# Packing a column block with the first weight, and spreading row parameters by products with ones

**Profiler page.** One profiled execution on the slowest core, in us unless ns is written; L12 is line 12 of the kernel. 1 busy time (PEld: TensorE's weight loads), 2 busy tenths in 40 slices (PEclk: granted clock), 3 DMA queues, 4 the chain that ended last, 5 costly groups with the idle time before them and its releaser, 6 DMA issues.

```text
span 149.9 us, 2721 instructions; the slowest of 8 cores (147.3 to 149.9 us)
## 1 busy us (share of the span) xinstructions
PE 120.1 (80%) x922; PEld 86.2 (58%) x922; DVE 103.9 (69%) x298; ACT 79.1 (53%) x137; POOL 55.4 (37%) x102
## 2 busy tenths in 40 slices
PE   7702999999999998688866489999989999984500
PEld 7301888789778898265846355556555757533300
DVE  0004325975998877959795827899899789888682
ACT  3003113255443998325664499878699787822200
POOL 7991000003000633058353043040133462778673
PEclk9995556999999999999999999999999999999855
DMA  4379960000000000000545000077000000010011
GB/s 88 97 238 297 340 198 20 4 2 0 0 0 4 0 0 2 0 0 16 161 108 143 3 4 0 2 207 215 7 0 0 0 4 0 0 57 18 0 37 35
DMA packets 6511, 8.65 MB, mean 58 GB/s; under 512 B 864, under 2 KB 5344, under 8 KB 6240
## 3 DMA queue, kind: packets, MB, share of 16 engines
q1 hardware_dynamic: 5744, 7.54, 16.8%
q0 software_dynamic: 192, 0.52, 1.2%
q10 hardware_dynamic: 560, 0.40, 1.1%
HBM read 4.79 MB, written 0.52 MB: 35 GB/s over the span
## 4 chain that ended last, share of the span: by engine, by line
DVE 16%; PE 14%; POOL 9%; issue 8%; DMA 3%; ACT 3%; SPq 1%; POOLq 1%; DVEq 0%
PE sc L1612 5%; DVE probs L1185 5%; PE side L1625 4%; POOL rstd L512 4%; DMA Ks<-att 3%; DVE stat L1130 3%; ACT probs L720 2%; POOL var L507 2%; PE sc L1610 2%; DVE y1n L1141 2%; DVE mv L1134 1%; PE side L1579 1%; DVE attn L1163 1%; PE side L1432 1%; DVE low L1017 1%
## 5 line engine op out<-in xcount | busy, mean ns | idle before, releaser
L1612 PE MATMUL sc<-Qs,Ks 99*128 99x256 bf16 x128 | 23.3, 274 | 0.7 <-ACT probs L720 0.4
L1185 DVE TENSOR_TENSOR probs<-sc,neg_heads 128x1024 f32<-128x1024 f32 x18 | 21.4, 1219 | 2.8 <-PE sc L1612 2.7
L720 ACT ACTIVATE probs<-probs 128x1024 f32<-128x1024 f32 x18 | 18.8, 1056 | 3.7 <-DVE probs L1185 3.6
L1625 PE MATMUL side<-probs,v 128*32 128x256 f32 x256 | 17.1, 385 | 0.2 <-ACT probs L720 0.2
L1610 PE MATMUL sc<-neg_heads,ident_bf 128*128 128x256 bf16 x56 | 13.1, 274 | 3.8 <-DMA Ks<-att 3.4
L1612 PEld LDWEIGHTS sc<-Qs,Ks 99*128 99x128 bf16 x128 | 11.6, 98 | 6.8 <-DVE probs L1185 2.2
L720 ACT ACTIVATE probs<-sc 128x1024 f32<-128x1024 f32 x14 | 13.7, 1016 | 3.0 <-PE sc L1612 3.0
L512 POOL TENSOR_TENSOR rstd<-var,minus_half 128x1 f32<-128x1 f32 (+2 forms) x20 | 13.4, 671 | 1.6
L457 POOL TENSOR_TENSOR pos<-pos,neg 128x512 f32<-128x512 f32 x3 | 4.0, 1317 | 25.4 <-ACT neg L652 25.4
L1512 PE MATMUL side<-h,att 128*128 128x257 f32 x56 | 12.9, 381 | 0.0
L507 POOL TENSOR_SCALAR var<-mv 128x1 f32<-128x1 f32 (+2 forms) x20 | 4.9, 247 | 21.1 <-DVE mv L1134 20.7
(11 more groups left out here) (195 smaller groups left out, 261.5 us busy)
## 6 DMA issues: line engine op xcount, KB each, us to landing
Ks<-att SPq DMA_DIRECT2D x10, 128.0 KB, 2.4
Qs<-att SPq DMA_DIRECT2D x10, 128.0 KB, 3.4
probs<-in_adj_cols_dram SPq DMA_DIRECT2D x1, 1024.0 KB, 13.9
probs<-in_adj_rows_dram SPq DMA_DIRECT2D x1, 1024.0 KB, 16.6
xT<-in_x_cols_dram SPq DMA_DIRECT2D x2, 256.0 KB, 7.7
x_nat<-in_x_dram SPq DMA_DIRECT2D x2, 256.0 KB, 12.1
probs<-in_attention_rows_dram SPq DMA_DIRECT2D x1, 384.0 KB, 9.1
rows_b<-in_rows_dram SPq DMA_DIRECT2D x1, 320.0 KB, 13.4
```

What stands on the lines that cost most here:

```text
L720: nc.scalar.activation(probs[:, u % 2, e, :], src, ACT.Exp, scale=SCALE).then_inc(S["probs_ready"][s], 1)
L1185: nc.vector.tensor_tensor(probs[:, u % 2, e, :].rearrange("p (j i) -> p j i", i=HN), keys_of(sc[k % 2][:, :, :]), neg_heads[:, :, h * HN:( ...
L1612: last = nc.tensor.matmul(dst[:, j, :], Ks[s][:, g * GH + e, j * P:(j + 1) * P], Qs[s][:, g * GH + e, queries], start=not on_tensor(s, k), ...
L1625: last = nc.tensor.matmul(side(f"acc_{u}", s)[e * STRIP:(e + 1) * STRIP, 0:HN], v[s][:, j, g, e, :], probs[:, u % 2, e, j * HN:(j + 1) * H ...
```

**Timings so far.**

| what | value |
|---|---|
| time, median of 3 | 150.39 us (150.08 to 150.77) |
| span of the profiled execution, slowest core | 149.9 us |
| spans of the 8 cores | 147.3 to 149.9 us |
| PE busy | 120.1 us (80%) |
| DVE busy | 103.9 us (69%) |
| ACT busy | 79.1 us (53%) |
| POOL busy | 55.4 us (37%) |
| bytes moved by DMA | 8.65 MB, mean 58 GB/s |

**Task.**

```python
# x: 16 samples x 512 nodes x 128; adj: 512 x 512
def L0(x, adj):
    out = relu(x @ mlp1_w + mlp1_b)              # 128 -> 256, mlp1_b is a column per output
    out = elu(gat(relu(out), None, W_fc, a_fc)) + out
    out = relu(out @ mlp2_w + mlp2_b)
    out = elu(gat(relu(out), adj, W_hand, a_hand)) + out
    return relu(out)

def gat(inp, mask, W, a):
    h = inp @ W
    f1, f2 = h @ a[:F], h @ a[F:]                # as columns: inp @ (W @ a[:F]), inp @ (W @ a[F:])
    e = leaky_relu(f1[:, :, None] + f2[:, None, :])
    if mask is not None: e = where(mask > 0, e, NEG_INF)
    return elu(softmax(e) @ h)

def L1(x, adj):                                  # masked attention of 8 heads, feed-forward
    x = layernorm(x + heads(x, adj), ln1_g, ln1_b)
    return layernorm(x + relu(x @ w1 + b1) @ w2 + b2, ln2_g, ln2_b)

x = layernorm(x + L0(x, adj));  return layernorm(x + L1(x, adj))
```

**Patch.** The six columns are laid behind the 256 columns of the first weight on the host, and one load brings both. The attention vectors and the five parameter rows are laid into one row of 1,408 numbers, loaded into one partition. TensorE multiplies it by a row of ones, which gives every partition a copy in PSUM: `a_fc` (512 columns) right after the two first products, the rest (512 + 256 + 128 columns) after `hidden1(1, 1)`. `prepare_fc` reads `a_fc` from PSUM; ScalarE copies the rest into SBUF in three copies.

```diff
-        W1 = sb("W1", [P, H])
-        cols = sb("cols", [P, HC + 4])
+        W1 = sb("W1", [P, H + HC + 4])
+        cols = W1[:, H:]
+        ones_row = sb("ones_row", [1, P])
...
+        row_in = probs[0:1, 0, 2:4, :].rearrange("p a c -> p (a c)")[:, 2 * C:2 * C + ROW_PARAMS]
+        wa_tmp = probs[:, 0, 1, 2 * P:2 * P + H]
+        a_fc_b = side("a_fc", 0)
+        a_hand_b = probs[:, 0, 2, 0:2 * C]
...
-            def load_attention_rows():
-                sp.dma_start(a_rows_b, rows_of_attention).then_inc(a_loaded, 16)
+            def load_rows():
+
+                sp.dma_start(row_in[:, :], row_params.rearrange("(o n) -> o n", o=1)).then_inc(rows_loaded, 16)
...
             def load_hand():
 
-                sp.dma_start(rows_b[:, :], rows_of_params).then_inc(hand_loaded, 16)
                 sp.dma_start(Wh[:, 2:2 + C], W_hand).then_inc(hand_loaded, 16)
...
             load_xT(0)
-            load_attention_rows()
+            load_rows()
             load_xT(1)
...
             def load_first():
-                act.dma_start(W1[:, :], mlp1_w).then_inc(W1_loaded, 16)
+                act.dma_start(W1[:, :], mlp1_wc).then_inc(W1_loaded, 16)
                 act.dma_start(Wfc[:, :, 2:2 + H], W_fc.rearrange("(k p) n -> p k n", p=P)).then_inc(Wfc_loaded, 16)
-                act.dma_start(cols[:, :], columns).then_inc(cols_loaded, 16)
 
             def load_tables():
                 act.wait_ge(dve_const_set, 2)
                 nc.scalar.activation(warm[:, :], zero_b[:, :], ACT.Exp)
-                act.wait_ge(cols_loaded, 16)
+                act.wait_ge(W1_loaded, 16)
...
+            def keep_rows():
+
+                act.wait_ge(rows_spread, 4)
+                nc.scalar.copy(rows_b[:, 0:4 * C], side("rows", 0)).then_inc(spread_kept, 1)
+                nc.scalar.copy(rows_b[:, 4 * C:5 * C], side("a_hand", 0)[:, 2 * C:3 * C]).then_inc(spread_kept, 1)
+                nc.scalar.copy(a_hand_b, side("a_hand", 0)[:, 0:2 * C]).then_inc(spread_kept, 1)
...
             relu_out1(1, 1)
+            keep_rows()
             positive1(0, 0)
...
             def prepare_fc():
-                dve.wait_ge(a_loaded, 16)
+                dve.wait_ge(rows_spread, 1)
                 dve.wait_ge(Wfc_loaded, 16)
...
             def prepare_hand():
                 dve.wait_ge(hand_loaded, W_HAND)
+                dve.wait_ge(spread_kept, ROWS_KEPT)
...
+            def spread_row(dst, lo, hi):
+
+                return nc.tensor.matmul(dst, ones_row[:, :], row_in[:, lo:hi], start=True, stop=True)
+
+            def spread_attention():
+                pe.wait_ge(warm_set, 2)
+                pe.wait_ge(rows_loaded, 16)
+                spread_row(side("a_fc", 0), 0, 2 * H).then_inc(rows_spread, 1)
+
+            def spread_params():
+                spread_row(side("rows", 0), A_ALL, A_ALL + 4 * C).then_inc(rows_spread, 1)
+                spread_row(side("a_hand", 0)[:, 0:2 * C], 2 * H, A_ALL).then_inc(rows_spread, 1)
+                spread_row(side("a_hand", 0)[:, 2 * C:3 * C], A_ALL + 4 * C, A_ALL + 5 * C
+                           ).then_inc(rows_spread, 1)
...
             hidden1(0, 0)
             hidden1(0, 1)
+            spread_attention()
             released("out1_ready", 0, 2, 1)
             hidden1(1, 0)
...
             hidden1(1, 1)
+            spread_params()
             released("h1_copied", 0, 4, 4)
             count_rows()
```

More of the change, by code:

```diff
@@ L14 @@
 CORES = 8
+ROW_PARAMS = 2 * 256 + 2 * 128 + 5 * 128
 B, N, C = 16, 512, 128
@@ L84, with gnn_kernel @@
 AX_X = mybir.AxisListType.X
-def gnn_kernel(nc, x, x_cols, adj_rows, adj_cols, mlp1_w, mlp2_w, W_fc, W_hand, w_qkv, w1, w2, columns, rows,
-               attention_rows, out):
+def gnn_kernel(nc, x, x_cols, adj_rows, adj_cols, mlp1_wc, mlp2_w, W_fc, W_hand, w_qkv, w1, w2, row_params, out):
     x_dram = x.rearrange("b (p t) c -> b p t c", t=T)
@@ L219, in gnn_kernel @@
         adj_rows_loaded = sem("adj_rows_loaded")
-        a_loaded = sem("a_loaded")
+        rows_loaded = sem("rows_loaded")
+        rows_spread = sem("rows_spread")
+        spread_kept = sem("spread_kept")
         Wfc_loaded = sem("Wfc_loaded")
         W1_loaded = sem("W1_loaded")
-        cols_loaded = sem("cols_loaded")
         hand_loaded = sem("hand_loaded")
@@ L239, in gnn_kernel @@
         occupied_spread = sem("occupied_spread")
-        occupied_kept = sem("occupied_kept")
         bound_made = sem("bound_made")
@@ L310, in half_of @@
             return TAIL_TILES[p][0] // HT
-        rows_of_attention = attention_rows.rearrange("(o n) -> o n", o=1).broadcast_to((P, 2 * H + 2 * C))
-        rows_of_params = rows.rearrange("(o n) -> o n", o=1).broadcast_to((P, 5 * C))
-        W_HAND = 16 * 2
+        W_HAND = 16
+        ROWS_KEPT = 3
+        A_ALL = 2 * H + 2 * C
         W_ALL = 16 * 4
@@ L449, in query_cols @@
                 pool.wait_ge(S["x1T_copied"][s], count("x1T_copied", s))
-                pool.wait_ge(occupied_kept, 1)
+                pool.wait_ge(spread_kept, ROWS_KEPT + 1)
                 nc.gpsimd.tensor_tensor(x1T_q[s][:, :], x1T[s][:, :], occupied_b[:, :], ALU.mult
@@ L530, in add_bias2 @@
                     pool.wait_ge(S[f"x1_{h}_ready"][s], count(f"x1_{h}_ready", s))
-                pool.wait_ge(hand_loaded, W_HAND)
+                pool.wait_ge(spread_kept, ROWS_KEPT)
                 nc.gpsimd.tensor_tensor(xc[s][:, :, :], x1[s][:, :, :], over_tiles(be2_b, T), ALU.add
@@ L724, in keep_occupied @@
                 act.wait_ge(occupied_spread, 1)
-                nc.scalar.copy(occupied_b[:, :], side("occupied", 0)).then_inc(occupied_kept, 1)
+                nc.scalar.copy(occupied_b[:, :], side("occupied", 0)).then_inc(spread_kept, ROWS_KEPT + 1)
             def take_group(s, u):
@@ L891, in set_constants @@
                 nc.vector.memset(warm_bf[:, :].bitcast(F32), 0.0).then_inc(warm_set, 1)
+                nc.vector.memset(ones_row[:, :], 1.0).then_inc(warm_set, 1)
                 nc.vector.memset(minus_one[:, :], -1.0).then_inc(dve_const_set, 1)
@@ L897, in attention_columns @@
                 for end in range(2):
-                    link(nc.vector.tensor_tensor_reduce(out=wa_tmp[:, 0:width], in0=W[:, 2:2 + width],
-                                                        in1=a[:, end * width:(end + 1) * width], scale=1.0,
+                    link(nc.vector.tensor_tensor_reduce(out=wa_tmp[:, 0:width],
+                                                        in0=a[:, end * width:(end + 1) * width],
+                                                        in1=W[:, 2:2 + width], scale=1.0,
                                                         scalar=0.0, op0=ALU.mult, op1=ALU.add,
@@ L954, in head_masks @@
                 dve.wait_ge(masks_T_set, 1)
-                dve.wait_ge(occupied_kept, 1)
+                dve.wait_ge(spread_kept, ROWS_KEPT + 1)
                 nc.vector.tensor_tensor(neg_heads[:, :, :], neg_T[:, :, :],
@@ L1733, in _ @@
             hidden2(0, 1)
-            pe.wait_ge(occupied_kept, 1)
+            pe.wait_ge(spread_kept, ROWS_KEPT + 1)
             project1(1, 1)
@@ L1741, in _ @@
             project2(0, 1)
+            pe.wait_ge(spread_kept, ROWS_KEPT)
             project1(1, 2)
@@ L1936, in _ @@
             feed_out(1, 2)
-_INS = ["x", "x_cols", "adj_rows", "adj_cols", "L0_gnn_mlp1_w", "L0_gnn_mlp2_w", "L0_gnn_W_fc", "L0_gnn_W_hand",
-        "L1_gnn_w_qkv", "L1_gnn_w1", "L1_gnn_w2", "columns", "rows", "attention_rows"]
+_INS = ["x", "x_cols", "adj_rows", "adj_cols", "first_weights", "L0_gnn_mlp2_w", "L0_gnn_W_fc", "L0_gnn_W_hand",
+        "L1_gnn_w_qkv", "L1_gnn_w1", "L1_gnn_w2", "row_params"]
 _COLUMNS = ["L0_gnn_mlp2_b", "L1_gnn_b1", "L1_gnn_ln1_g", "L1_gnn_ln1_b"]
@@ L1956 @@
     laid["adj_cols"] = _np.asarray(inputs["adj"]).T.reshape(N, N)[:, tiles]
-    laid["columns"] = _np.stack([*_np.asarray(inputs["L0_gnn_mlp1_b"]).reshape(HC, P)]
-                                + [_np.asarray(inputs[name]) for name in _COLUMNS], axis=1)
-    laid["rows"] = _np.concatenate([_np.asarray(inputs[name]) for name in _ROWS])
-    laid["attention_rows"] = _np.concatenate([_np.asarray(inputs[name])[:, 0]
-                                              for name in ("L0_gnn_a_fc", "L0_gnn_a_hand")])
+    columns = _np.stack([*_np.asarray(inputs["L0_gnn_mlp1_b"]).reshape(HC, P)]
+                        + [_np.asarray(inputs[name]) for name in _COLUMNS], axis=1)
+    laid["first_weights"] = _np.concatenate([_np.asarray(inputs["L0_gnn_mlp1_w"]), columns], axis=1)
+    laid["row_params"] = _np.concatenate([_np.asarray(inputs[name])[:, 0]
+                                          for name in ("L0_gnn_a_fc", "L0_gnn_a_hand")]
+                                         + [_np.asarray(inputs[name]) for name in _ROWS])
     w_qkv = _np.asarray(inputs["L1_gnn_w_qkv"])
```

**Outcome.** Run time went down by 2.6%.

The changed kernel took 147.19 us (median; 146.51 to 147.39 where nothing disturbed it) against 150.53 us for the kernel before in the same comparison. The ratio is 0.9742 with a 95% interval of 0.9689 to 0.9796: 3.9 us faster, by 3.1 to 4.7 us.

A forecast was written before the change was run, and what follows sets the result against it. Where the change acts, the kernel was taken to be bound by loads. The sum 150.4 - 3.1 - 1.3 + 0.5 was given as 145.5 us, moved to 146.2 us for later waits, range 144.0 to 148.8 us.

The forecast's parts named there:

- The ReLU starts near 6.9 us once the columns come with the weight: ScalarE's first ReLU moves from 13.33 to near 6.9 us; if no load lands earlier, scores are read 2.0 us sooner.
- 384 KB less in the queue at 339 GB/s are 1.1 us, so the lead where the scores are read is 3.1 us: Ahead of the adjacency, 384 KB less save 1.1 us; masks and scores come near 16.2 us, 3.1 us gained.
- The clock stays up longer and gives 1 to 2 us: TensorE idles less; if its clock stays up longer, the following projections and transposes give another 1 to 2 us.
- The added products show by 0.5 us: Products of 896 columns before the row counts take 1.7 us; with ScalarE's copies they may show by 0.5 us.
- The other side, a single row landing past 15 us: The late row stops TensorE, VectorE and ScalarE, giving about 152 us; chance of slower by over 0.5%: 0.06.

**Why the prediction was right, and where its steps were wrong.**

The forecast was 146.2 us (144.0 to 148.8), and the kernel took 147.2 us instead of 150.5 us. Direction and size hold, but with some luck: two terms of the sum were too small in opposite directions and partly cancelled, and the terms were added up wrongly by 1.0 us.

**The main cause of the measured gain** is that the early loads land sooner. In the mean of the cores the load of Wfc took 5.2 us instead of 10.0 us from issue to landing, the adjacency columns 9.05 instead of 13.56 us. VectorE's masks, its step on the adjacency columns, began at 11.13 instead of 15.76 us, and VectorE reads the first node scores at 12.84 us instead of 18.58 us. The 4.6 us at the masks come from both parts of the change. With 384 KB put back in the old place of SP's queue and everything else of the change kept, the masks began 2.2 us later (13.29 us) when all partitions got one row, and 1.8 us later with data of the core's own. The kernel before, which has the same repeated load and in addition the columns by themselves, is another 2.5 us later (15.76 us). Its repeated parameter rows have no part in this: with them and packed columns the masks began at 13.22 us.

The time went back too: to 151.4 and 151.9 us with the repeated row in the old place and 149.7 and 149.9 us with own data, beside 150.3 us for the kernel before; with the load one place later it was 150.2 to 151.9 us beside 151.9 us. That does not say that the 384 KB were the whole gain, as these kernels still pay 1.8 us for the added products, which the kernel before doesn't have. That one row was fetched 128 times was not the main cost: of the 2.6 us by which Wfc came later, 2.1 us were there with own data as well. The further 1.7 us at the reading of the scores came from the single row, which landed later behind the repeated load.

**The ReLU starts near 6.9 us once the columns come with the weight: right.** It started at 6.35 us in the mean of the cores, released by TensorE. The prediction gave this step 2.0 us if no load landed earlier. No run shows it by itself. The nearest are the four cores whose loads still came late with the packing done alone: they read the scores at 16.22 us in the mean, the same cores of the kernel before at 18.34 us. But 0.9 us of these 2.1 us were there already at the masks, so the step was worth about 1.3 us there.

**384 KB less in the queue at 339 GB/s are 1.1 us, so the lead where the scores are read is 3.1 us: wrong, the step that was furthest off.** The measured lead was 5.7 us (18.58 less 12.84). The term was sized from the rate of a later stretch, 16 to 18 us. In the stretch that mattered, 4 to 8 us, the kernel before moved 70 to 90 GB/s on its slowest core, with its DMA engines busy for a share of 0.25 and 0.30 only, and the changed one 181 to 258 GB/s. The same 384 KB put back cost 1.7 to 2.2 us at the masks instead of 1.1 us. The rest came from a place that the prediction had taken only for a wait: the load of the columns. Packed columns alone, with both repeated loads in place, brought Wfc from 10.0 to 7.9 us and the masks from 15.8 to 13.2 us in the mean; the row and products alone brought the masks to 11.7 us, both together to 11.1 us. The two parts do not add up there. Why 3 KB of columns hold up other loads by 2.5 us while the repeated rows are in the queue too, and by 0.5 us without them, was not tested.

**The clock stays up longer and gives 1 to 2 us: right, at the low end.** From the reading of the scores to the attention weights the kernel before took 5.45 us and the changed one 4.41 us in the mean, a gain of 1.0 us; on the slowest cores it was 6.04 and 5.43 us. The granted clock still fell to 0.50 of full speed, which is 1.2 of 2.4 GHz; on the slowest cores it was back at 1.00 by 18 us instead of by 26 us. TensorE had stood idle for about 7 us in the kernel before, from 7.2 to 14.1 us, and in that gap it fell. With the packing alone two cores had 1.00 in every window up to 22 us and needed 3.6 and 3.7 us for the same steps.

**The added products show by 0.5 us: wrong, the term was mis-sized.** It had their duration right (1.7 us forecast for 896 columns, 1.77 us measured) but took more than two thirds of it to be hidden. They stand in TensorE's in-order stream ahead of the row counts and the first attention product, and TensorE was the engine that came last there. From the start of the attention weights to the first attention product the kernel before took 1.9 us, the changed one 3.7 us, and the kernel with the packing alone, which lacks these products, 1.9 us. The cost is 1.8 us.

**The sum was added up wrongly.** 150.4 - 3.1 - 1.3 + 0.5 is 146.5 us and not 145.5 us. So the forecast of 146.2 us lies below its own terms and holds nothing for later waits; with the 0.7 us that were meant for them it would have been 147.2 us. At the first attention product the terms give a lead of 3.9 us; measured were 5.7 + 1.0 - 1.8, which is 5.0 us by the means (from unrounded numbers). The mean span ended 4.5 us shorter and the time 3.9 us (3.1 to 4.7). So something was lost behind that product: the lead was 4.1 us, in the mean, when VectorE masked the first scores of the heads. Which later wait took it was not isolated.

**The other side, a single row landing past 15 us, did not happen.** The product that needs it started at 6.63 us on the slowest core. With a load of 384 KB ahead of it in the queue it came at 10.05 us on the slowest core, so such a delay is possible, and depends on what stands ahead of the row in the queue.

**Whether both parts were needed is shown only in part.** The packing alone gave a ratio of 0.982 (0.977 to 0.987), the row and the products alone 0.990 (0.985 to 0.994), both 0.974 (0.969 to 0.980). So packing without the row comes close, and the intervals overlap. In the profiled executions it even had the lower mean span (142.9 us against 143.9 us), but its cores came apart, 140.4 to 145.4 us, and the slowest core sets the time. What the row buys, as far as the profiled executions show it, is that all eight cores get Wfc early (4.5 to 5.8 us from issue to landing, and 4.6 to 5.9 us with the row and the products alone), at the price of 1.8 us of products.

**What to carry to other kernels.**

At the start of a kernel, look at what stands in the queues ahead of and beside the loads that something waits for, and do not price a byte by the best rate of the trace: 384 KB at 339 GB/s are 1.1 us, and 1.7 to 2.2 us were measured. Nor does the rate of the disturbed stretch price it: at 80 GB/s the same bytes would be 4.9 us (an estimate). Look at the share in which the DMA engines are busy, too; where it is low, a load can land late with few bytes ahead of it. A row that is needed in all partitions can come once and be spread by TensorE, but its products belong into a stretch where TensorE waits for something else; in the stream ahead of its next urgent product they cost their full time. Compare all cores: a change that speeds up only half of them leaves the time to the others. And add the terms of a forecast up twice.

**What the runs showed of the hardware.**

**VectorE's mask instruction ended with GpSimd's memset.** On all eight cores of the changed kernel the scores were read at exactly 12.84 us, although the masks ahead of them started anywhere from 10.93 to 11.32 us. Timeline of core 3:

```profile
10.03 1.80 POOL L446 MEMSET Ks<- 3x2048 f32 x1
...
10.93 1.99 DVE L942 TENSOR_SCALAR neg_T<-probs 128x2048 bf16<-128x2048 int32 x1 [0.66 <-DMA probs<-in_adj_cols_dram]
12.84 0.14 DVE L975 TENSOR_REDUCE local<-side 128x1 f32<-128x4 f32 x1
```

The same instruction took 1.23 us on every core before, where it began at 15.46 us or later, after the memset's end at 11.83 us; here it took 1.59 to 1.99 us, the longer the earlier it began, and always ended near 12.91 us. That is as if its work had begun only when the memset was over. The variants show the same: where the step began before 11.7 us it ended at 12.91 to 12.93 us, and where it began at 11.83 us or later it took 1.23 us. The Trainium skill, in "SBUF — State Buffer", section "SBUF: two separate sides", says that VectorE and GpSimd contend for one pair of ports, which VectorE takes in a mode with two ports or with two inputs from SBUF (then only against a GpSimd instruction that reads SBUF), that it is an exclusive lock for a whole instruction, and that the other one fully blocks. The trace agrees: the end stands still while the start moves by 0.4 us, and VectorE's steps on Wfc, which ran beside other memsets, took 0.42 us each in both kernels. So loads that let the masks begin before about 11.7 us gain nothing more here as long as the memset stands where it does. This was read from the traces and not tested by moving the memset.

**Neighbouring cores can see very different loads.** With the packed columns alone, the load of Wfc took 6.3 to 6.6 us on the even cores and 9.1 to 9.3 us on the odd ones of the same chip, in the profiled execution. The changed kernel had 4.5 to 5.8 us on all cores. Why the cores differ was not tested.

**One place in the queue decided whether Wfc was held up.** With 384 KB of a repeated row put back behind the load of the single row (5.5 KB), Wfc landed after 4.1 to 6.2 us; with the same load ahead of it, after 7.6 to 8.1 us. With rows of the adjacency put back behind the single row, it was 4.0 to 5.1 us on seven cores and 7.6 us on one. The two loads are issued by different engines. The Trainium skill, "DMA: Bandwidth & Descriptors", section "Queues, rings and completion order", says that each DMA engine serves its queue rows in turn, a whole packet at a time. The traces agree in so far as a load on SP's queue moved the landing of one on ScalarE's queue by 2.9 us (7.85 less 4.96 us, in the means).

**A core can run slowly while its record shows the full clock.** With 384 KB of a repeated row put back one place later, the slowest core (core 2) has 1.00 in every window up to 22 us, but its node scores took 3.55 us, and 1.92 us on most cores of the changed kernel:

```profile
12.85 3.55 PE L1519 MATMUL side<-Wfc,out 128*128 128x2 f32 x16
...
12.00:14.00 2.00, 2.00 (x8) 1.18 (x6) 1.65 (x5) 0.69 (x1) 0.00 (x0) 1.00 0.99 344
```

Where the record showed 0.50 throughout, in the kernel before, they took 3.41 us. So the duration of a known product is to be read beside the granted clock.
